# Two gated cross-attention layers on one core: jump codes one chunk later, value products between the hops of the walk back, context rows loaded into used-up space

**Profiler page.** One profiled execution on the slowest core, in us unless ns is written; L12 is line 12 of the kernel. 1 busy time (PEld: TensorE's weight loads), 2 busy tenths in 40 slices (PEclk: granted clock), 3 DMA queues, 4 the chain that ended last, 5 costly groups with the idle time before them and its releaser, 6 DMA issues.

```text
span 604.8 us, 9679 instructions
## 1 busy us (share of the span) xinstructions
PE 442.6 (73%) x3777; PEld 261.5 (43%) x3777; DVE 374.0 (62%) x987; ACT 262.0 (43%) x447; POOL 88.3 (15%) x104
## 2 busy tenths in 40 slices
PE   3987766766422269959522879999998999959996
PEld 1332322332111149829501335665665566634442
DVE  7335685778866666178477648678778777152222
ACT  4343556656400056106410135664665566725442
POOL 1000000000100000187788000011101101100000
PEclk9988888888755558979955869999999999968999
DMA  8300154542335000032349800535724734000000
GB/s 297 129 2 0 36 150 127 165 148 77 115 109 138 1 1 1 4 43 78 92 117 217 168 0 2 116 71 124 154 63 94 153 129 153 2 2 0 0 1 15
DMA packets 35933, 49.83 MB, mean 82 GB/s; under 512 B 9296, under 2 KB 25744, under 8 KB 35888
## 3 DMA queue, kind: packets, MB, share of 16 engines
q1 hardware_dynamic: 34064, 45.55, 28.7%
q0 software_dynamic: 1536, 3.67, 2.1%
q10 hardware_dynamic: 288, 0.00, 0.0%
HBM read 39.76 MB, written 9.45 MB: 81 GB/s over the span
## 4 chain that ended last, share of the span: by engine, by line
PE 51%; DVE 27%; issue 6%; POOL 6%; ACT 5%; DMA 5%; DVEq 0%; ACTq 0%
DVE mx L1023 9%; PE banks L1544 8%; PE banks L1520 7%; POOL arena L552 6%; DVE work L1224 5%; PE banks L1410 5%; PE banks L1614 4%; PE banks L1622 4%; PE banks L1572 3%; DMA key_parts<-arena 3%; PE banks L1383 2%; PE banks L1282 2%; PE banks L1489 2%; PE banks L1286 2%; DVE arena L1202 1%
## 5 line engine op out<-in xcount | busy, mean ns | idle before, releaser
L1023 DVE TENSOR_REDUCE mx<-banks 112x1 f32<-112x500 f32 x192 | 118.8, 673 | 37.0 <-PE banks L1520 37.0
L789 ACT ACTIVATE arena<-banks 128x896 f32<-128x896 f32 x96 | 87.9, 917 | 62.3 <-PE banks L1572 60.9
L1520 PE MATMUL banks<-ctxT,arena 128*112 128x500 bf16 x144 | 58.7, 419 | 9.9 <-DVE mx L1023 7.9
L1544 PE MATMUL banks<-arena 128*32 128x112 f32 (+1 forms) x1536 | 56.7, 265 | 0.8 <-ACT arena L789 0.8
L1572 PE MATMUL banks<-arena,ctxT 128*128 128x112 bf16 (+1 forms) x576 | 47.2, 213 | 0.8 <-issue 0.8
L1572 PEld LDWEIGHTS banks<-arena,ctxT 128*128 128x128 bf16 (+1 forms) x576 | 38.9, 103 | 15.7 <-issue 4.5
L685 ACT ACTIVATE work<-work,rowc 100x112 f32<-100x112 f32 x60 | 17.2, 379 | 59.0 <-DVE work L1240 54.5
L1224 DVE SCALAR_TENSOR_TENSOR work<-twice,banks,arena 128x202 f32<-128x202 f32 x68 | 29.5, 434 | 19.2 <-PE banks L1383 19.2
L1544 PEld LDWEIGHTS banks<-arena 128*32 128x32 f32 (+1 forms) x1536 | 33.6, 109 | 17.5 <-issue 12.2
L1383 PE MATMUL banks<-acc,blk 128*128 128x1 f16 x69 | 12.9, 187 | 38.2 <-DVE work L1224 38.2
L1202 DVE TENSOR_TENSOR_SCAN arena<-work,arena 128x100 f32<-128x100 f32 x70 | 29.9, 427 | 17.2 <-ACT work L633 14.8
(11 more groups left out here) (252 smaller groups left out, 756.0 us busy)
## 6 DMA issues: line engine op xcount, KB each, us to landing
ctxT<-key_parts SPq DMA_DIRECT2D x36, 375.0 KB, 7.8
key_parts<-arena SPq DMA_DIRECT2D x24, 281.2 KB, 3.0
ctxT<-in_ctx_T SPq DMA_DIRECT2D x12, 500.0 KB, 8.9
arena<-in_ctx_nat SPq DMA_DIRECT2D x8, 750.0 KB
arena<-key_parts SPq DMA_DIRECT2D x12, 375.0 KB, 14.0
key_parts<-work SPq DMA_DIRECT2D x8, 281.2 KB, 3.1
arena<-in_L_ffn_W SPq DMA_DIRECT2D x1, 2048.0 KB, 8.9
arena<-in_L_ffn_w_q SPq DMA_DIRECT2D x1, 512.0 KB, 6.2
```

The lines of the kernel that those rows point to most:

```text
L789: nc.scalar.activation(Pt[0:rows, g % 2, :].rearrange("p (a n) -> p a n", a=2), banks[0:rows, 2 + 2 * (g % 2):4 + 2 * (g % 2), 0:HQ // 2], ...
L1023: nc.vector.tensor_reduce(mx3[:, b % 2, u // NPIECE, u % NPIECE:u % NPIECE + 1], ps[k % (6 if b == 0 else 2)][0:2 * NJ, 0:PIECE], AX_X, AL ...
L1520: nc.tensor.matmul(ps[k % ring][0:2 * NJ, 0:PIECE], QP[:, u // NPIECE, b, :], KP[b % 3][:, u // NPIECE, (u % NPIECE) * PIECE:(u % NPIECE + ...
L1544: last = nc.tensor.matmul(ps[6 + b % 2][q:q + 32, o:o + 2 * NJ], vals[0:rows, v0:v0 + 32], Pt[0:rows, g % 2, 2 * t * NJ:2 * (t + 1) * NJ], ...
```

**Starting point.**

| | us |
|---|---|
| median of 3 runs | 606.56 (604.69 to 607.31) |
| the profiled execution, device time | 606.61 |
| its span in the trace | 604.8 |
| granted TensorE clock, mean | 0.854 |
| busy: PE, DVE, ACT, POOL | 442.6, 374.0, 262.0, 88.3 |
| DMA | 49.83 MB, mean 82 GB/s |

**Computes.**

```python
x = x + tanh(g_xattn[0]) * L0_xattn(ctx, layernorm(x))     # alignment by dynamic time warping
x = x + tanh(g_ffn[0])   * L0_ffn(layernorm(x), ...)       # product-key memory, 8 heads, 8192 experts
x = x + tanh(g_xattn[1]) * L1_xattn(layernorm(x), ctx)     # 16 heads over the 1500 context rows
x = x + tanh(g_ffn[1])   * L1_ffn(layernorm(x), ...)       # 8 experts of 512, top 2

def align_one(small, large):          # small: 1500 context rows, large: 56 queries
    D = pairwise_euclidean(small, large)
    R = dtw_cost(D)                   # r = d + min(up, left, diagonal)
    i_idx, j_idx, valid = backtrack(R, 1500, 56)
    return zeros_like(large).at[j_idx].add(small[i_idx] * valid)

def L1_xattn(query, key, value, ...):
    K, V = key @ Wk + bk, value @ Wv + bv
    attn = softmax(Q K^T / sqrt(8)); return (attn V) @ Wo + bo
```

**Patch.**

- **Start.** The first layer norm goes in two parts (`PAIR_COLS`, 112 and 336 columns), each with its own bank, mean, variance and root. The scaling of the queries stands ahead of DVE's float16 constants. The Tanh of the gates moves from ACT's start to behind the key pieces, with a one-column Sqrt (`warm`) behind it.
- **Distances.** DVE does six `d2_of` ahead of scan step 0 in place of five, the rest at steps 1, 3, 5, 7 and 8. PE's `lane_columns` and ACT's copy stand one unit later.
- **Codes.** `rows_not_left` of a chunk stands two steps later on DVE; `jump_codes` of a chunk stands one chunk later on PE and alternates between banks 3 and 2; `rise_signs` stands behind the first key piece of a chunk. The last chunk of five is split in four steps and one (`CODES`).
- **Walk back.** From hop 6 on, one or two of the 96 value products follow each hop product on PE; their copies on ACT use four banks in place of two. `vals` moves to the start of the arena, over the used-up distances, and POOL fills its fixed columns during the scan.
- **Natural context.** Two loads remain between the key stores; batch 0 is loaded at the walk's start and batches 3 to 7 go into the columns of `ctxT` whose values are done.
- **Weights.** One packed load `wts` (128 x 701) takes the place of 26 small loads; the memory weights arrive turned and zero-padded in one load `fold_w` (128 x 1536) at the end of the scan, so PE's 16 turning products and three ACT copies go, and the fold stands right behind the walk.
- **Sums.** The products of the even and the odd batch alternate slab by slab. The value products behind the token products are gone.
- **Key parts.** Batches 0 and 1 are loaded as soon as the sums are done, two loads at a time, and no longer behind the gather and the values.

The core of the diff:

```diff
-            for u in range(PAIRS + 1):
+            for u in range(PAIRS + 2):
                 d2_of(u)
...
-            D2_AT = {2: 5, 4: 6, 5: 7, 7: 9, 9: 10, 10: 11}
+            D2_AT = {1: (6,), 3: (7,), 5: (8, 9), 7: (10,), 8: (11,)}
             for t in range(STEPS):
...
+                if t % TB == 0 and t >= 2 * TB:
+                    rows_not_left(t // TB - 2)
                 if t % TB == 1 and t >= TB:
                     jump_inputs(t // TB - 1)
-                if t % TB == 3 and t >= TB:
-                    rows_not_left(t // TB - 1)
...
             ve.wait_ge(s_scan, STEPS)
-            jump_inputs(NTB - 1)
+            rows_not_left(NTB - 1)
+            jump_inputs(NTB)
             jump_targets(NTB - 2)
-            rows_not_left(NTB - 1)
+            rows_not_left(NTB)
             jump_targets(NTB - 1)
+            jump_targets(NTB)
...
-                if u % PAIRS == 0:
-                    pe.wait_ge(s_dist, u)
+                if u % PAIRS == 1 and u > 1:
+                    pe.wait_ge(s_dist, u - 1)
                     lane_columns(u // PAIRS - 1)
...
                     if i == KEY_STEPS[k][0]:
-                        jump_codes(k - 1)
+                        jump_codes(k - 2)
...
             for k in range(2, NTB):
-                rise_signs(k - 1)
                 for i in KEY_STEPS[k]:
                     key_step(i)
+                    if i == KEY_STEPS[k][0]:
+                        rise_signs(k - 1)
...
-            for t in range(STEPS - 1, 0, -1):
-                pe.wait_ge(s_hit, STEPS - t)
+            values = 0
+            for h in range(STEPS - 1):
+                t = STEPS - 1 - h
+                pe.wait_ge(s_hit, h + 1)
                 nc.tensor.matmul(ps[2][:, t - 1:t], blk16[:, :], acc[:, t - 1:t], start=True, stop=True
                                  ).then_inc(s_hop, 1)
+                if h == FIRST_VALUE_HOP:
+                    pe.wait_ge(s_kx[2], NKP)
+                due = max(0, h - FIRST_VALUE_HOP + 1) * NB * NCH // (STEPS - 1 - FIRST_VALUE_HOP)
+                for i in range(values, due):
+                    value(i)
+                values = due
...
+            for b in (0, *range(3, NB)):
+                if b >= 3:
+                    sp.wait_ge(s_vp, NCH // 4 * -(-(b - 2) * NW // NI))
+                sp.dma_start(nat[b], ctx_nat[:, b, :, :].rearrange("c s d -> c (s d)")).then_inc(s_nat2[b], 16)
...
-                for s in range(NS):
-                    rows = nat[:, b, s, :] if b < RING else \
-                        dist[:, ((b - RING) * NS + s) * D:((b - RING) * NS + s + 1) * D]
-                    last = nc.tensor.matmul(ps[SUM_BANK[g]][64 * par:64 * par + NJ, 0:D],
-                                            Pm[:, g % 2, s, par * NJ:(par + 1) * NJ], rows,
-                                            start=(s == 0), stop=(s == NS - 1))
+                for s in slabs:
+                    for par in range(2):
+                        b = 2 * g + par
+                        last = nc.tensor.matmul(ps[SUM_BANK[g]][64 * par:64 * par + NJ, 0:D],
+                                                Pm[:, g % 2, s, par * NJ:(par + 1) * NJ],
+                                                nat[b][:, s * D:(s + 1) * D],
+                                                start=(s == 0), stop=(s == NS - 1), skip_group_check=True)
```

More of the change, by code:

```diff
@@ L91, in build_gated_layers @@
     LN_BANK = (0, 0, 7, 0, 3, 0, 3)
+    PAIR_COLS = ((0, 2 * NJ), (2 * NJ, TOK))
+    CODES = [(k * TB, TB) for k in range(NTB - 1)] + [(STEPS - TB, TB - 1), (STEPS - 1, 1)]
+    NCODES = len(CODES)
     TILES = (range(3), range(3, 4))
@@ L675, in _ @@
             rise_signs(NTB - 1)
+            rise_signs(NTB)
             for n in range(NKP, NKP + 2):
                 key_step(n)
+            act.wait_ge(s_small, 32)
+            nc.scalar.activation(gt[:, :], g4[:, :], ACT.Tanh).then_inc(s_gate, 1)
+            nc.scalar.activation(warm[:, :], epsc[:, :], ACT.Sqrt)
+            act.wait_ge(s_vz, 3)
+            for n in range(NCH // 4 * NB):
+                b, i = n // (NCH // 4), n % (NCH // 4)
+                act.wait_ge(s_vp, n + 1)
+                tail = NI - (NCH - 1) * P if i == NCH // 4 - 1 else P
+                for r, c0, c1 in ((P, 0, 4),) if tail == P else ((P, 0, 3), (tail, 3, 4)):
+                    dst = vals[0:r, (b * NCH + 4 * i + c0) * VW:(b * NCH + 4 * i + c1) * VW].rearrange(
+                        "p (c g w) -> p c g w", g=VT, w=VTW)
+                    last = nc.scalar.activation(
+                        dst[:, :, :, 0:2 * DH],
+                        ps[4 + n % 4][0:r, c0 * D:c1 * D].rearrange("p (c g w) -> p c g w", g=VT, w=2 * DH),
+                        ACT.Copy)
+                last.then_inc(s_vc, 1)
             def path_starts(g):
@@ L1431, in tokens @@
                 last.then_inc(s_xnk, 1)
-            sums(0, 0)
-            sums(0, 1)
-            sums(1, 0)
-            sums(1, 1)
-            pe.wait_ge(s_foldc, 1)
-            for c in range(8):
-                last = nc.tensor.matmul(ps[1][:, c * 2 * NK:(c + 1) * 2 * NK], wqT[:, c * P:(c + 1) * P],
-                                        keyT[:, c * 2 * NK:(c + 1) * 2 * NK], start=True, stop=True)
-            last.then_inc(s_fold, 1)
-            sums(2, 0)
-            sums(2, 1)
-            sums(3, 0)
+            sums(0, range(NS))
+            sums(1, range(NS))
+            sums(2, range(NS))
+            sums(3, range(NS // 2))
+            pe.wait_ge(s_fold_sb, 1)
             sums_transposed(0)
-            sums(3, 1)
+            sums(3, range(NS // 2, NS))
             pe.wait_ge(s_xr, 1)
```

408 lines of the change are left out of this document (194 added, 214 removed).

**Effect.** Faster: a run takes 5.3% less time than it did.

| | before | after |
|---|---|---|
| median | 604.89 us (601.62 to 607.31, 10 runs) | 573.88 us (568.65 to 580.10, 10 runs) |
| ratio | | 0.947, 95% interval 0.943 to 0.951 |
| profiled execution: span | 604.8 us | 577.6 us |
| granted clock, mean | 0.854 | 0.852 |

The change takes 31 us off. The prediction was 568.7 us with a range of 562 to 582.

What follows compares the result with a forecast made beforehand. Bounds by stage: late PE and DVE in distances, DVE in the scan, hops in the walk, PE in the sums, POOL in the gather. -10.1 - 13.9 - 3.7 + 3 - 1 - 12.2 = -37.9 us, giving 568.7 us, range 562 to 582.

Steps and rivals of the forecast that it cites:

- rival A: Scan: the ring of four key pieces paces it, price +11 over the forecast's 3, 580 us; chance 0.14.
- the scan: From scan step 10, DVE's 18.2 us of waits for the sign go; 94.05 becomes 80.15 us, -13.9 us.
- the sign is made behind the first piece of a chunk and needed over 3 us later: Scan: this slack and idle time return most of 10 us of key ring delays, leaving +3 us of waits.
- signs of being wrong: ACT's key-store waits over 13 us, hops over 0.8 us, sums at 0.2 us a product, or a longer gather.
- Tail: Behind the last scan step: last chunk's inputs made for one step only, 3.3 us in place of 7.0, -3.7 us.
- Distances: PE need not stop for late norm additions; scan step 10 starts at 53.4 in place of 63.50 us, -10.1 us.
- Walk: Walk back: 34 of 62 hops carry two value products, late only at the low clock; +3 us.
- I take a third: Walk: a third of the 9 us price if all hops ran at the low clock level.
- Rival F: Walk: every hop carries its products in full, 44 us in place of 3, 610 us; chance 0.02.
- Between walk and masks: Spreading products take 1.2 us at the full clock level in place of 2.23, -1 us.
- Sums: Alternated products run side by side, masks set the pace; 22.3 us in place of 34.49, -12.2 us.
- Behind the sums: Layer norm to gather and beyond: POOL sets the gather's 46.02 us, early key parts bring nothing; 0 us.

Runs made afterwards that it cites:

- full undo: Changed kernel with the distances' norm additions, PE's lane products and ACT's lane copy all in the old order; ratio 0.967 to the kernel before.
- a0_again: The changed kernel run once more without any edit, in a second set of runs; ratio 0.955 to the kernel before.
- serial row: Changed kernel with the sums of the even batch of a pair ahead of those of the odd one again; ratio 0.964 to the kernel before.
- partial undo: Changed kernel with the distances' norm additions and lane products in the old order, ACT's copy not behind root and squares; ratio 0.959.
- codes-first run: Changed kernel with a chunk's code products ahead of its first key step on PE, context loads left in place; ratio 0.947.
- b4: Changed kernel, context loads behind key stores, codes first, slab-wise masks, last pair's sums first, one value product behind the first 42 hops, two behind 27; 560.65 us.

**Why the prediction was right, and where it was not.**

**In sum.** 573.88 us lies inside 562 to 582, 5.2 over the forecast. The stage sum of the profiled span was 566.9 and came out at 577.6: 27.2 us less than before and not 37.9. The range held because it had been drawn to take in rival A, and nearly the whole of the difference is that one stage; the median lies closer to the forecast than the trace because most executions were faster than the profiled one.

**The step that failed** is the scan, "the sign is made behind the first piece of a chunk and needed over 3 us later", and the +3 us taken from it. Predicted from step 10 to the first hop (scan and tail): 101.05 - 13.9 - 3.7 = 83.5 us; measured 93.6 and 93.2. The 18.2 us for the sign did go. The stall behind a context load was priced rightly (some 3 us each; ACT waited 3.66 and 3.31), but the slack that was to return it was the slack of the sign. The codes on PE stand behind the same key pieces, and `jump_targets` needs them: a second path from the ring to DVE, for which nothing was counted. The outcome has the price of rival A (+10 to +11), which had too small a chance (0.14), but only in part its mechanism: with the context loads away DVE waits 4.0 us for codes, and with the codes ahead of the key step too 0.7, so the ring by itself does not pace the scan. Two of the prediction's own signs of being wrong came: ACT's waits for key stores over 13 us (15.3) and hops over 0.8 us. Without these waits the stretch is 81.4 us, 2 under what the terms gave. That the sign's move took the 18.2 us away is read from the waits; no run put it back alone.

**Tail.** From the start of the last scan step to the first hop 7.42 us became 4.53 (141.50 to 146.03): -2.9 against -3.7, inside its bounds.

**Distances.** -10.1 predicted, -11.1 measured, step 10 at 52.41 against 53.4. The size was right and the reason was not: the text put the gain on additions that no longer stand behind a waiting scan step; they and PE's lane products are worth 0.9 us, ACT's order 9.5. The additions were late because the scan step ahead of them waited for ACT's copy, which stood behind a root that needed PE's next unit. The full undo reaches 62.70 us and not 63.50, so up to 0.8 us belong to the new start.

**Walk.** 53.1 us predicted, 55.9 and 53.9 measured, and a granted clock of 0.68 in after where over 0.8 was expected. A hop with two products is late at the low clock and on time at the full one, in the timeline of DVE in the changed kernel:

```profile
151.84 0.43 DVE L1208 SCALAR_TENSOR_TENSOR work<-twice,banks,arena 128x202 f32<-128x202 f32 x1 [0.28 <-PE banks L1385]
...
152.91 0.43 DVE L1208 SCALAR_TENSOR_TENSOR work<-twice,banks,arena 128x202 f32<-128x202 f32 x1 [0.63 <-PE banks L1385]
...
153.64 0.43 DVE L1208 SCALAR_TENSOR_TENSOR work<-twice,banks,arena 128x202 f32<-128x202 f32 x1 [0.28 <-PE banks L1385]
...
196.16 0.43 DVE L1208 SCALAR_TENSOR_TENSOR work<-twice,banks,arena 128x202 f32<-128x202 f32 x1 [0.27 <-PE banks L1385]
...
196.87 0.43 DVE L1208 SCALAR_TENSOR_TENSOR work<-twice,banks,arena 128x202 f32<-128x202 f32 x1 [0.27 <-PE banks L1385]
197.59 0.43 DVE L1208 SCALAR_TENSOR_TENSOR work<-twice,banks,arena 128x202 f32<-128x202 f32 x1 [0.27 <-PE banks L1385]
```

1.07 us for a hop behind two products at the low clock, 0.73 behind one, 0.71 to 0.72 behind any at the full clock. The delay is 0.35 us in place of 0.27, and the clock stayed low longer than "I take a third": 17 of the pairs were late in after, about half, and 12 in a0_again. The changed kernel spreads the products over 63 hops (6 to 68), so 33 hops carry two and not 34. Rival F has no ground: in after one product costs nothing at either clock, and two cost nothing at the full one.

**Between walk and masks.** -1 us, as measured (4.46 to 3.45), and 4.46 again where the clock stayed low.

**Sums.** Predicted with the stage behind them 34.0 us to the gather (22.3 + 11.65), measured 34.6 and 34.1. Within it the first group's products ran at a clock of 0.53 for 6.6 us, behind 3.9 us in which PE waited for masks, and DVE waited 1.9 us for a mask buffer: "masks without gaps" was not so. The Trainium skill, page "TensorE: Matmul & The Clock Gate", section "Part 3: Packing small matmuls — row/col tiling", lets a weight load overlap running products only with another row group. The trace does not bear this out: in the serial row above, weight loads and products of the same rows are each busy for 6.00 of 6.00 us. That the pairs would stay in sequence by this rule was the prediction's own step; they use the same rows and take 0.11 in place of 0.19 us a product, and the measurement decides.

**Behind the sums.** The gather window is 45.90 us for 46.02, with 36.41 us of POOL for 36.53, and the key parts loading beside it did not lengthen it. From the gather on 1.9 us less in one trace, 0.6 in the other; 0 had been predicted. Neither the packed weights, nor the new start, nor the earlier key parts were undone by themselves, so what is said of them rests on the traces alone.

**What to carry to other kernels.**

Where a wait is removed, follow every path from the late resource to the bound engine, not only the one that showed in the trace: here the key ring reached DVE through the sign and through the codes, and the slack of the one said nothing of the other. Keep large loads out of a queue of small stores that free a ring, and put products that a bound engine needs ahead of those that only fill. Filler between dependent hops should fit at the low clock, one product where two would need the full one; and a copy that another engine waits for should stand on its own engine ahead of work that needs a result which the waiting engine releases.

**What the hardware did that was not expected.**

The moment at which PE gets fast is not the same from run to run, and the changed kernel has more places where it matters. In the start the eight norm products take 1.87 us in eight of the thirteen traces after the change (after and the twelve runs) and 1.05 to 1.41 us in the other five. One of each kind, of the partial undo and of the changed kernel again:

```profile
15.71 1.05 PE L1295 MATMUL banks<-ones,arena 128*128 128x1 f32 x8
16.70 1.06 PE L1266 MATMUL banks<-ctxT,arena 128*64 128x500 f32 x4
```

```profile
15.78 1.87 PE L1295 MATMUL banks<-ones,arena 128*128 128x1 f32 x8
17.58 1.93 PE L1266 MATMUL banks<-ctxT,arena 128*64 128x500 f32 x4
```

All later work then shifts by some 2.3 us. The first products of a unit (L1266) take 1.06 us in the one and 1.93 in the other, nearly the factor of two between the clock's levels. That it is the clock is an inference, since the granted clock reads 1.00 at this place in both traces. In the walk the record of the clock does show it: the codes-first run had a full clock within 14 us, b4 only after 32 us (rows above), and the walks with pairs took from 50.3 to 55.9 us with the same instructions. The windows of the codes-first run, to be read against those of after:

```profile
141.07:155.00 13.93, 9.56 (x53) 7.23 (x54) 8.21 (x38) 5.64 (x10) 0.00 (x0) 0.67 0.53 150
155.00:167.00 12.00, 10.28 (x70) 7.13 (x69) 7.36 (x35) 3.69 (x8) 0.00 (x0) 1.00 0.36 102
```

In after PE was busy for 12.00 of 12.00 us from 160 to 172 at 0.50, in b4 for 21 us on end, while the codes-first run had 1.00 with 10.28 of 12.00. These two places, 2.3 and up to 5.7 us, are of the size by which the changed kernel's runs spread more (568.65 to 580.10) than those of before (601.62 to 607.31). What decides the moment stays open.
